# Last two tiles of a recommender tower: exponentials ahead of the spreads, weight fetches divided, one inversion brought forward, second dense layer in two places

## The diff under test

In step 126 and step 127 (`late` on ACT), ACT takes three exponentials before the first copy of inverses, one more before the second, and the fifth before the third and fourth. DVE inverts the sums of tile 126 between the second and third quarter of the normalising of tile 125, and PE pools the first three quarters of tile 125 behind the sums of tile 126. Of the six homes fetched behind the dense weights after tile 125's inverses, four are fetched one step later. The second half of the early part of the second dense layer moves from step 129 to step 130, and the third layer from step 130 to step 131. SP waits for the copy of the previous tile's part before it reads a new part of `inv_bc`.

```diff
--- before.py
+++ after.py
@@ -286,6 +286,7 @@
                 sp.wait_ge(inv_out, 16 * (m + 1))
                 for b in range(GROUPS):
                     again = bass.AP(there.tensor, there.offset + 2 * G1 * b, [[2 * GROUPS * G1, KH], [0, FB], [1, 2 * G1]])
+                    need(sp, spread1, GROUPS * (m - 1) + b + 1)
                     sp.dma_start(inv_bc[:, b, :], again).then_inc(inv_in[b], 16)
 
             def pieces_by(n):
@@ -313,7 +314,9 @@
                     sp.dma_start(w1[0:HG, :, :], dram["w1"][0:4 * HG, :].rearrange("(c p) n -> p c n", p=HG)).then_inc(mlp_in, 16)
                     sp.dma_start(w1[HG:HG + DENSE, 0, :], dram["w1"][4 * HG:4 * HG + DENSE, :]).then_inc(mlp_in, 16)
                     sp.dma_start(w2, dram["w2"].rearrange("(c p) n -> p c n", p=P)).then_inc(mlp_in, 16)
-                    fetch_last(len(early_homes), len(early_homes + first_layer_homes))
+                    fetch_last(len(early_homes), len(early_homes) + 2)
+                if n == TILES - 1:
+                    fetch_last(len(early_homes) + 2, len(early_homes + first_layer_homes))
                 for k in range(fetched, min(ringed, pieces_by(n) + CW1_RING)):
                     fetch_cw1(k)
                 fetched = min(ringed, pieces_by(n) + CW1_RING)
@@ -500,11 +503,15 @@
                     need(dve, wd_ready, o)
                     dve.tensor_reduce(top_d[:, :, :], wd[o % 2][:, :, :, :], X, ALU.max).then_inc(wd_top, 1)
 
+            def invert(m):
+                dve.wait_ge(sum1_done, m + 1)
+                need(dve, inv_out, 16 * m)
+                dve.reciprocal(inv1[:, :], sum_ps).then_inc(inv1_ready, 1)
+
             def step(n):
                 prev = tile(n - 1)
-                if prev:
-                    dve.wait_ge(sum1_done, n)
-                    dve.reciprocal(inv1[:, :], sum_ps).then_inc(inv1_ready, 1)
+                if prev and n != TILES - 1:
+                    invert(n - 1)
                 if tile(n + 3):
                     m = n + 3
                     dve.wait_ge(exp0_ready, m + 1)
@@ -522,6 +529,8 @@
                         dve.stream_shuffle(r1_dup[:, h, :], r1[:, :], [KH * h + k % KH for k in range(K)]).then_inc(r1_spread, 1)
                 if prev:
                     for b in range(GROUPS):
+                        if n == TILES - 2 and b == 2:
+                            invert(n)
                         normalise(n - 1, b)
                 prepare(n)
                 q = n % BLOCK_TILES - EMB_STEP
@@ -588,16 +597,18 @@
                     act.copy(pooled[:, :, :], pooled_view[:, :, 0:G1]).then_inc(pooled_copied, 1)
                 if n == TILES + 1:
                     relu_h2(0, 0, EARLY)
-                    relu_h2(1, 0, EARLY)
+                late = here and not tile(n + 2)
                 if here:
                     exp1(n, 0)
-                if prev:
+                if prev and not late:
                     spread(n - 1, 0)
                 if k is not None:
                     copy_z(k)
+                if n == TILES + 2:
+                    relu_h2(1, 0, EARLY)
                 if here:
                     exp1(n, 1)
-                if prev:
+                if prev and not late:
                     spread(n - 1, 1)
                 if tile(n + 2):
                     m = n + 2
@@ -611,15 +622,17 @@
                         need(act, z1_done, PIECES * (m // OCT - 1))
                     dst = stage[m // OCT % 2][:, :, :, GROUPS * (m % OCT):GROUPS * (m % OCT + 1)]
                     act.copy(dst[:, :, 0:K, :], pt_ps[:, :, 0, :].rearrange("p c (f b) -> p c f b", b=GROUPS)).then_inc(pooled_kept, 1)
-                    late = pt_ps[:, :, 1, :]
-                    late = bass.AP(late.tensor, late.offset, [late.ap[0], late.ap[1], [K + 1, GROUPS], [GROUPS, FB]])
-                    act.copy(dst[:, :, K:F, :].rearrange("p c f b -> p c b f"), late).then_inc(pooled_kept, 1)
+                    others = pt_ps[:, :, 1, :]
+                    others = bass.AP(others.tensor, others.offset, [others.ap[0], others.ap[1], [K + 1, GROUPS], [GROUPS, FB]])
+                    act.copy(dst[:, :, K:F, :].rearrange("p c f b -> p c b f"), others).then_inc(pooled_kept, 1)
                 if n == TILES:
                     relu_h1(0, 0, EARLY)
                     relu_h1(1, 0, EARLY)
                 if here:
                     exp1(n, 2)
-                if prev:
+                if late:
+                    spread(n - 1, 0)
+                elif prev:
                     spread(n - 1, 2)
                 if n == TILES:
                     relu_h1(2, 0, EARLY)
@@ -627,12 +640,17 @@
                     keep_z(k)
                 if here:
                     exp1(n, 3)
-                if prev:
+                if late:
+                    spread(n - 1, 1)
+                elif prev:
                     spread(n - 1, 3)
                 if n == TILES:
                     relu_h1(3, 0, EARLY)
                 if here:
                     exp1(n, 4)
+                if late:
+                    spread(n - 1, 2)
+                    spread(n - 1, 3)
                 if tile(n + 1):
                     m = n + 1
                     act.wait_ge(r1_spread, 2 * (m + 1))
@@ -728,6 +746,7 @@
                 pe.wait_ge(exp1_ready, NI * m + i + 1)
                 if i == 0:
                     pe.wait_ge(res_copied, min(m + 3, TILES))
+                    need(pe, inv1_ready, m)
                 for h in range(2):
                     for b in range(GROUPS):
                         last = pe.matmul(sum_ps[b * K:(b + 1) * K, :], sel_w[:, h, :],
@@ -857,13 +876,14 @@
                 if n == TILES + 1:
                     pe.wait_ge(h1_ready, H1 // P)
                     mlp_h2(0, 0, EARLY)
-                    mlp_h2(1, 0, EARLY)
-                if n == TILES + 2:
+                if n == TILES + 3:
                     pe.wait_ge(h2_ready, H2 // P)
                     pe.wait_ge(inv1_ready, TILES)
                     mlp_y(0, EARLY)
                 if k is not None:
                     z0_sum(k)
+                if n == TILES + 2:
+                    mlp_h2(1, 0, EARLY)
                 z1_at(0)
                 if here:
                     args1(n, 0)
@@ -886,7 +906,7 @@
                     pe.wait_ge(z_kept, z_kept_before(OCTS))
                     mlp_h1(0, 0, EARLY)
                     mlp_h1(1, 0, EARLY)
-                if prev:
+                if prev and n != TILES - 2:
                     pool1(n - 1, 0)
                 if n == TILES:
                     mlp_h1(2, 0, EARLY)
@@ -894,19 +914,22 @@
                 if here:
                     args1(n, 3)
                     sums(n, 1)
-                if prev:
+                if prev and n != TILES - 2:
                     pool1(n - 1, 1)
                 z1_at(2)
                 if n == TILES:
                     mlp_h1(3, 0, EARLY)
                 if here:
                     args1(n, 4)
-                if prev:
+                if prev and n != TILES - 2:
                     pool1(n - 1, 2)
                 if here:
                     sums(n, 2)
                     sums(n, 3)
                     sums(n, 4)
+                if n == TILES - 2:
+                    for b in range(GROUPS - 1):
+                        pool1(n - 1, b)
                 z1_at(3)
 
             turn_v(0)
```

## What the kernel has to compute

```python
e = jnp.stack([tbl_0[ids[:, 0]], ..., tbl_39[ids[:, 39]]], axis=1)   # 512 x 40 x 32
res = e
for wq, wk, wv, cw in params:            # layer 0: 40 -> 200, layer 1: 200 -> 200
    phi = jnp.einsum('bfk,bgk->bkfg', e * wk, res * wq)
    alpha = jax.nn.softmax(phi, axis=2)  # over the 40 fields f
    x = alpha * jnp.transpose(e * wv, (0, 2, 1))[:, :, :, None]
    res = jnp.einsum('bkc,cj->bjk', x.reshape(B, K, -1), cw[0])
    outs.append(res)
z = jnp.concatenate(outs, axis=1).sum(axis=-1)
h = jnp.concatenate([z, dense_ctx], axis=1)
h = jnp.maximum(h @ W_top1 + b_top1, 0.0)    # 416 -> 512
h = jnp.maximum(h @ W_top2 + b_top2, 0.0)    # 512 -> 256
y = h @ W_top3                               # 256 -> 1
```

## Where the time went without the edit

| what | before |
|---|---|
| median of 3 runs | 2722.54 us (2719.64 to 2724.04) |
| profiled execution, its time and its span | 2715.79 us, 2714.0 us |
| PE busy | 2575.2 us (95%) |
| DVE busy | 2008.2 us (74%) |
| ACT busy | 1831.1 us (67%) |
| POOL busy | 1913.1 us (70%) |
| PE busy, 2592 to 2615 us | 22.99 of 23 us |
| PE busy, 2615 to 2635 us | 15.15 of 20 us |
| PE busy, 2635 to 2659 us | 14.44 of 24 us |
| PE busy, 2659 to 2681 us | 19.40 of 22 us |

### Its profile

How to read it: one execution, slowest core, us unless ns; L and a number is a source line. 1 busy time by engine, 2 the same in 40 slices (tenths; PEclk the granted TensorE clock), 3 DMA queues, 4 the chain that set the end, 5 groups by cost and what they waited for, 6 DMA issues and landing times.

```text
span 2714.0 us, 87131 instructions
## 1 busy us (share of the span) xinstructions
PE 2575.2 (95%) x39316; PEld 1965.3 (72%) x39316; DVE 2008.2 (74%) x1714; ACT 1831.1 (67%) x2141; POOL 1913.1 (70%) x984
## 2 busy tenths in 40 slices
PE   0699999999999999999999999999999999999988
PEld 0577777777777777777777777777777777777765
DVE  0387887877777787877778777777877777787752
ACT  0377777677767777677777767777776776777652
POOL 7878778676778878766667878776676767767620
PEclk9899999999999999999999999999999999999998
DMA  1011233332333323323323333232322323223242
GB/s 36 21 53 58 64 87 91 91 94 81 90 91 88 96 87 86 97 85 91 89 83 94 88 95 88 84 97 86 93 87 82 93 81 101 87 82 107 86 132 97
DMA packets 136287, 231.77 MB, mean 85 GB/s; under 512 B 16635, under 2 KB 103483, under 8 KB 135916
## 3 DMA queue, kind: packets, MB, share of 16 engines
q1 hardware_dynamic: 130796, 223.56, 27.8%
q0 software_dynamic: 5120, 2.63, 0.7%
HBM read 213.02 MB, written 13.11 MB: 83 GB/s over the span
## 4 chain that ended last, share of the span: by engine, by line
PE 71%; DVE 9%; DMA 8%; ACT 6%; issue 3%; POOL 3%; ACTq 0%; POOLq 0%
PE wide L722 17%; PE bank_r L706 17%; PE bank_r L733 13%; PE bank_q L746 10%; PE wide L697 5%; DVE e L454 5%; DMA inv_bc<-inverse 4%; DMA inverse<-inv 4%; ACT e L558 4%; PE bank_z L783 3%; PE bank_q L754 2%; DVE inv L507 2%; ACT bank_i L565 2%; PE bank_q L763 2%; POOL rows L343 1%
## 5 line engine op out<-in xcount | busy, mean ns | idle before, releaser
L454 DVE TENSOR_TENSOR e<-e,bank_i 128x2000 f32<-128x2000 f32 x512 | 1145.6, 2237 | 496.7 <-ACT bank_i L565 496.1
L558 ACT ACTIVATE e<-wide 128x1600 f32<-128x1600 f32 x640 | 964.6, 1507 | 297.7 <-PE wide L722 294.0
L722 PE MATMUL wide<-xr,diag 32*128 32x200 f32 x10240 | 616.1, 354 | 35.6 <-ACT e L558 17.2
L706 PE MATMUL bank_r<-cw,x0t 128*128 128x200 f32 x3328 | 636.5, 343 | 3.3 <-ACT x0t L584 3.3
L706 PEld LDWEIGHTS bank_r<-cw,x0t 128*128 128x128 f32 x3328 | 558.1, 191 | 64.4 <-issue 60.3
L722 PEld LDWEIGHTS wide<-xr,diag 32*128 32x128 f32 x10240 | 421.3, 184 | 221.6 <-issue 113.4
L733 PE MATMUL bank_r<-e,consts 128*32 128x200 f32 x10240 | 511.3, 336 | 9.4 <-ACT res L606 8.9
L565 ACT COPY bank_i<-inv_bc 128x400 f32<-128x400 f32 x512 | 254.6, 497 | 327.8 <-DMA inv_bc<-inverse 182.2
L357 POOL TENSOR_TENSOR diag<-wd,consts 128x1280 f32<-128x1280 f32 x128 | 307.0, 2398 | 228.2 <-PE wide L722 227.5
L390 POOL TENSOR_TENSOR x_pad<-x_pad,ways 128x1600 f32<-128x1600 f32 x128 | 462.1, 3611 | 1.5 <-DVE x_pad L515 1.5
L746 PE MATMUL bank_q<-e,vsel 128*32 128x200 f32 x8192 | 447.5, 336 | 2.3 <-ACT stage L616 2.3
(11 more groups left out here) (77 smaller groups left out, 1766.5 us busy)
## 6 DMA issues: line engine op xcount, KB each, us to landing
inv_bc<-inverse SPq DMA_DIRECT2D x512, 200.0 KB, 3.2
cw<-in_cw SPq DMA_DIRECT2D x303, 312.5 KB
inverse<-inv SPq DMA_DIRECT2D x128, 100.0 KB
rows<-in_tbl,ids_sb POOLq DMA_INDIRECT x160, 2.6
e<-in_cw SPq DMA_DIRECT2D x6, 312.5 KB
x_pad<-in_cw SPq DMA_DIRECT2D x4, 312.5 KB
cw<-in_cw SPq DMA_DIRECT2D x1, 1200.0 KB
cw<-in_w SPq DMA_DIRECT2D x1, 800.0 KB
```

Of the source, the lines that this page charges most:

```text
L454: dve.tensor_tensor(part, part, inv_ps.unsqueeze(1).to_broadcast([P, NI, 2 * G1]), ALU.mult).then_inc(norm1_ready, 1)
L558: act.activation(e1[n % 2][:, :, i, :], wide[:, :, 0:2 * G1], ACT.Exp).then_inc(exp1_ready, 1)
L706: last = pe.matmul(res_ps, x0t[:, c, :], cw0[:, c, :], start=c == 0, stop=c == TCHUNKS - 1)
L722: last = pe.matmul(wide[:, b, h * G1:(h + 1) * G1], diag[at_b, h, i, :, :].rearrange("p k f -> p (k f)"), xr[n % 2][at_b, h, :], start=Tru ...
```

## A guess before measuring

No engine is full; a chain of waits sets the end. Tile 127's sums end at 2665 us, 5.8 later, plus 2 for slow matmuls, with about 0.7 hidden by the split: +7 us, so 2729.5 us, range 2721 to 2737.

## Measured

Run time stayed within half a per cent, up by 0.34%.

| what | before | after |
|---|---|---|
| median of 12 runs | 2718.77 us (2714.46 to 2724.58) | 2728.45 us (2723.93 to 2730.75) |
| ratio to before | | 1.0034 (95% interval 1.0026 to 1.0041) |
| span of the profiled execution | 2714.0 us | 2725.0 us |
| inversion of tile 125 to that of tile 127 | 43.81 us | 57.29 us |
| inversion of tile 127 to the end of the span | 54.8 us | 53.2 us |

The change made the kernel 0.34% slower, 9.7 us by the medians. (The ratios given in this document come with the runs and differ a little from the quotient of two medians.) The two profiled executions differ by 11.0 us, and three stretches add up to that: the first inversion comes 0.87 us earlier after, the stretch between the inversions is 13.5 us longer, the rest is 1.6 us shorter.

What follows compares the result with a forecast made beforehand.

Steps and rivals of the forecast that it cites:

- Tile 126's sums were to end about 15 us after tile 125's: Step 126: with the write and copies out of the exponentials' way, rounds take about 2.5 us; 15 us instead of 19.5.
- Normalising tile 125 was to end near 2637: Before step 127: normalising, with the inversion inside, ends near 2637 us; tile 127's arguments start near 2639, third exponential ends near 2646.3.
- Two circles of about 6.4 us: Step 127: two rounds of copy, normalise, pool, weights product, arguments, exponential, up to 2659 us; then 5.9 us to 2665.
- what matmuls at the low clock add behind TensorE's pauses: Step 127: PE idles over 3 us per ring; slower matmuls afterwards would add 0 to 4 us, taken as 2.
- The split of the second dense layer: Second dense layer: splitting it hides about 0.7 us of a copy.
- The forecast's way to the other side: Normalising tile 125 ends some 4 us sooner and rings overlap more: about 2716 us; chance of any faster result 0.12.

## Looking back

### Why the prediction came out as it did

Main cause, stated outright: in the step of tile 127 the change puts the copies of tile 126's inverses behind the third, fourth and fifth exponential on ACT, while PE's list still has the pooling of tile 126 between the arguments of those same exponentials. Copy, normalising, pooling, arguments and exponential then wait for each other in a circle of 8.1 and 8.2 us, passed twice, and the tail of a third stands ahead of the inversion. From the first copy to tile 127's inversion it took 24.2 us instead of 12.7. In the changed kernel, undoing only these late copies gave 2708.3 us, pooling tile 126 behind the sums instead gave 2712.0, against 2716.4 for the kernel before on the same chip; the late copies alone, put into the kernel before, gave 2724.2 us.

The forecast time, 2729.5 us, lies 1 us from the measured 2728.45, and that nearness is partly luck: it was counted from 2722.54 us, the median of three runs, and the median of twelve is 3.8 us lower, while the rise was forecast at 7 us and came to 9.7. The mechanism was right, the price of the clock in it too low.

Point by point:

- Tile 126's sums were to end about 15 us after tile 125's: right, 15.4 us between the inversions, 19.5 before.
- Normalising tile 125 was to end near 2637, tile 127's arguments to start near 2639 and its third exponential to end near 2646.3 us: right in order, a little short. Tile 125's inversion came 0.87 us earlier in the trace after; with that added, to count as in the trace before, they were at 2637.1, 2640.8 and 2648.6 us. The step from the first to the second was short, 2 us forecast and 3.6 measured: the pooling of tile 125's last quarters ran at 1.2 GHz (granted clock 0.50), 1.56 us each where the trace before has 0.86. So the 4 us gained in tile 126's step were lost again: tile 127's arguments began 25.3 us behind tile 125's inversion, 21.0 before. Their buffer came free late. Normalising tile 125 ended 21.8 us behind its inversion, 18.3 before, and 1.4 us of this difference are the inversion of tile 126 put in its middle.
- Two circles of about 6.4 us were to follow, then 5.9 us to the end of the sums: the mechanism was right. At full clock the size was too: with 13 matmuls of no use put into each pause of TensorE, one circle had its other matmuls at 2.4 GHz and took 6.8 us, some 0.4 to 0.5 of them the filling's. In the changed kernel itself the circle took 8.1 and 8.2 us, and the rest, from the third copy to the inversion, 7.9.
- The term that was mis-sized is what matmuls at the low clock add behind TensorE's pauses, "0 to 4 us, I take 2". It came to about 5.5 us behind the third exponential: 3.5 in the two circles (16.3 us, 12.8 forecast) and 2.0 in the last pooling and the sums (48 matmuls took 3.49 us in the chain, where they took 2.07). The matmuls behind all three pauses ran at a granted clock of 0.50 at first. With the 2.3 us ahead of the circle (third exponential at 2648.6 instead of 2646.3 us), the stretch between the inversions became 13.5 us longer, where 7.8 had been summed, and the span 11.0 us longer. The medians moved by 9.7 us, against a forecast of 7.
- The split of the second dense layer was to hide about 0.7 us: the wait for the copy of `z_acc` ahead of the folding matmuls, 0.69 us in the trace before, is gone after. The rest of the 1.6 us behind the last inversion is the last first-layer product, 4.66 instead of 5.46 us; the granted clock fell from 1.00 to 0.50 during it in both. In the four other traces, one of them without the split, this end took from 52.2 to 55.2 us, so the split's worth can't be told by times.
- The forecast's way to the other side was a time near 2716 us, where circles overlap and the write of inverses no longer queues. The write still queued. It was issued at 2631.35 us and landed at 2639.36, 8.0 us, though only two of the six weight fetches for the last tiles had been issued ahead of it, where all six had before; but nothing waited for it, since the first copy stood behind the third exponential until 2647.61 us. The overlap was there to be had, only with one of the two lists, ACT's or PE's, put right: those are the 2708.3 and 2712.0 us above.

The circle rests on lists that are worked through in their order. On ACT, the parts of tile 126's inverses were read back from 2639.36 us on, in 3.3 us each (median), but the first was copied only at 2647.61 us, behind the third exponential. On PE, the fourth arguments, for which `wide` had been free since the third exponential ended at 2647.7 us, were begun only at 2652.7 us, behind the pooling that waited for DVE. The Trainium skill, page "TensorE: Matmul & The Clock Gate", section "Part 2: What happens when you issue a matmul", says that matmuls stay in program order and only weight loads are pulled ahead. The trace agrees, as these arguments did not pass the pooling.

What stays open: why undoing the late copies gives 8 us less than the kernel before by the times, when its one profile shows 44.85 us between the inversions against 43.81; it is of its slowest execution. Nor is it known why the late copies alone cost 7.8 us by the medians and 11.4 us between the profiles. Whether the early inversion and the divided fetches are worth anything by themselves was not tried. How much of the loss the low clock makes up is worked out from the traces above and was not measured by a time.

### What to carry to other kernels

When one engine's list is reordered, follow each moved instruction around all the engines that wait for it: a copy put behind an exponential is harmless only if nothing ahead of that exponential's input, on any other list, waits for the copy. Here the order was right in one step, where the pooling had been moved along, and wrong in the next, where it had not. Count a new circle at both clock levels of TensorE, as an engine that idles in it may pay twice, and take the higher figure where the idle time comes once per round: here every such circle without filling ran its pooling at 1.2 GHz (1.56 us instead of 0.88).

### What the runs showed of the hardware that was not expected

TensorE's clock fell while the engine was busy. These are stretches of the changed kernel with 13 matmuls of no use put into each pause of TensorE (start and end in us, length, busy time of PE, its weight loads, DVE, ACT and POOL with their instructions, then granted TensorE clock, DMA share, GB/s):

```profile
2646.40:2648.00 1.60, 1.60 (x15) 1.60 (x15) 1.24 (x1) 0.32 (x1) 0.00 (x0) 1.00 0.69 249
2648.00:2649.50 1.50, 1.50 (x18) 1.45 (x21) 0.99 (x1) 0.00 (x0) 0.00 (x0) 0.98 0.14 53
2649.50:2651.00 1.50, 1.50 (x20) 0.91 (x24) 0.00 (x0) 0.00 (x0) 0.00 (x0) 0.50 0.00 0
...
2661.50:2663.00 1.50, 1.45 (x13) 1.45 (x14) 1.08 (x1) 0.39 (x1) 0.00 (x0) 1.00 0.05 17
2663.00:2664.00 1.00, 1.00 (x7) 1.00 (x7) 1.00 (x1) 0.00 (x0) 0.00 (x0) 0.55 0.00 0
```

From 2646.4 us on there is no idle time, yet the clock goes from 1.00 to 0.50 at 2649.5 us; it does so again near 2663 us, amid the third filling. In another pause of the same kernel, filled from 2654.8 to 2657.9 us, it stayed at 1.00. In the 18 us up to 2648 us PE had been busy for 10.90. So busy matmuls in a pause did not by themselves keep the clock up here, and what would have is open.

A small write of 100 KB, that of the inverses, took 2.5 us from issue to landing with the DMA engines at rest (2673.2 us in the trace after, DMA share 0.00). Behind weight fetches that had been issued on the same queue it took 7.15 us before and 9.52 with the late copies alone, both with all six weight fetches for the last tiles ahead of it, and 8.0 after, 6.6 with the late copies undone, 6.6 with the pooling put behind the sums and 7.35 with the filled pauses, all with two of the six. So the number of fetches ahead did not set it alone; what made these differ is not shown.
